# Selective-scan stage: decay factors in four SBUF buffers, y in two PSUM banks, and weights of finished stages released

## The edit

The decay factors move from two PSUM banks to four buffers in SBUF, and the decay of a slot waits for the scan of four slots before. The two banks that this frees let `y_ps` have two, one for each direction, so that the first state of a direction waits only until y of two directions before was read. To make room in SBUF, `build` nests its allocations: the weights of the earlier stages, which lived until the end, are released before `mamba`, and `await_loads` takes several loads. The instructions and their order on each engine in `mamba` stay the same.

```diff
--- before.py
+++ after.py
@@ -2051,6 +2051,7 @@
     SLOTS = 2 * NST
     RING = 8
     LAG = 4
+    DEEP = 4
     with ExitStack() as ctx:
         def sb(name, shape, dt=F32):
             return ctx.enter_context(nc.sbuf_tensor(f"G_{name}", shape, dt))
@@ -2079,8 +2080,8 @@
         c_wide = sb("c_wide", [P, 2, QUAD, COLS])
         mixed = sb("mixed", [P, COLS])
         c_rows = nc.dram_tensor("G_c_rows", [2, NST, COLS], F32).ap()
-        drive_ps, decay_ps = ps("drive_ps", [P, P // BLK, COLS]), ps("decay_ps", [P, 2, G, T])
-        y_ps, ring_ps = ps("y_ps", [P, COLS]), ps("ring_ps", [P, COLS])
+        drive_ps, decays = ps("drive_ps", [P, P // BLK, COLS]), sb("decays", [P, DEEP, G, T])
+        y_ps, ring_ps = ps("y_ps", [P, 2, COLS]), ps("ring_ps", [P, COLS])
         names = ("total_ready xc_ready sq_ready summed_sq var_ready rstd_ready xn_ready h_plus turned xp_ready conv_ready th_ready u_ready "
                  "z_ready zth_ready zg_ready low_ps low_ready dt_ps mag_ready exp_ready ln_ready positive_ready t1_ready dt_chain dt_ready du_ready "
                  "bt_ready diag_ready duT_ps duT_ready filled drive_copied decay_ready scanned weighted summed mixed_done gated_done "
@@ -2095,7 +2096,7 @@
             @block.vector
             def _(dve):
                 nc.vector.memset(xp[:], 0.0)
-                nc.vector.memset(decay_ps[:], 0.0)
+                nc.vector.memset(decays[:], 0.0)
                 nc.vector.memset(ones[:], 1.0)
                 for k, c in enumerate(DIRS):
                     for j in range(2):
@@ -2220,7 +2221,7 @@
                     dve.wait_ge(summed, (kk + 1) * NST)
                     wait_reuse(dve, out_ready, kk)
                     nc.vector.scalar_tensor_tensor(out=mixed[:, :], in0=u[:, p, k, :], scalar=S["G_D" + DIRS[k]][:, 0:1],
-                                                   in1=y_ps[:, :], op0=ALU.mult, op1=ALU.add).then_inc(mixed_done, 1)
+                                                   in1=y_ps[:, k, :], op0=ALU.mult, op1=ALU.add).then_inc(mixed_done, 1)
 
                 def add_out(k, n):
                     kk = n * 2 + k
@@ -2236,7 +2237,7 @@
                         dve.wait_ge(drive_copied, m + HALF)
                     dve.wait_ge(decay_ready, m + 1)
                     wait_reuse(dve, summed, m - RING + 1)
-                    nc.vector.tensor_tensor_scan(state[:, slot % RING, :], decay_ps[:, slot % 2, :, :].rearrange("p g t -> p (g t)"),
+                    nc.vector.tensor_tensor_scan(state[:, slot % RING, :], decays[:, slot % DEEP, :, :].rearrange("p g t -> p (g t)"),
                                                  drive[:, slot // HALF % 2, slot % HALF, :, :, :].rearrange("p g b t -> p (g b t)"),
                                                  0.0, ALU.mult, ALU.add).then_inc(scanned, 1)
 
@@ -2413,8 +2414,8 @@
                     k, s, m = slot // NST, slot % NST, n * SLOTS + slot
                     if s == 0:
                         act.wait_ge(dt_ready, n * 2 + k + 1)
-                    wait_reuse(act, scanned, m - 1)
-                    nc.scalar.activation(decay_ps[:, slot % 2, :, 1:], dt[:, k * (1 + p), :].rearrange("p (g t) -> p g t", g=G)[:, :, 1:],
+                    wait_reuse(act, scanned, m - DEEP + 1)
+                    nc.scalar.activation(decays[:, slot % DEEP, :, 1:], dt[:, k * (1 + p), :].rearrange("p (g t) -> p g t", g=G)[:, :, 1:],
                                          ACT.Exp, scale=S["G_a" + DIRS[k]][:, s:s + 1]).then_inc(decay_ready, 1)
 
                 def copy_drive(half, pair, b, n):
@@ -2564,8 +2565,8 @@
                     s, m = slot % NST, n * SLOTS + slot
                     pe.wait_ge(weighted, m + 1)
                     if s == 0:
-                        wait_reuse(pe, mixed_done, n * 2 + slot // NST)
-                    nc.tensor.matmul(y_ps[:, :], ident[:, :], state[:, slot % RING, :], start=(s == 0), stop=(s == NST - 1)).then_inc(summed, 1)
+                        wait_reuse(pe, mixed_done, n * 2 + slot // NST - 1)
+                    nc.tensor.matmul(y_ps[:, slot // NST, :], ident[:, :], state[:, slot % RING, :], start=(s == 0), stop=(s == NST - 1)).then_inc(summed, 1)
 
                 def slot(j, n, p):
                     f, l = n + 1, n + 2
@@ -2990,13 +2991,13 @@
         sp.dma_start(dst, src).then_inc(held_loaded, 16)
 
 
-def await_loads(nc, started):
-
-    loaded, count = started
+def await_loads(nc, *started):
+
     with nc.Block() as block:
         @block.sync
         def _(sp):
-            sp.wait_ge(loaded, count)
+            for loaded, count in started:
+                sp.wait_ge(loaded, count)
 
 
 def build(nc, A, out):
@@ -3004,23 +3005,30 @@
         S = {"ctx": ctx, "pending": []}
 
 
-        first, values_loaded = load_weights(nc, S, A, ["first", "A"])
-        _, early = load_weights(nc, S, A, ["L0", "C", "L1"], hold=True)
-        await_loads(nc, first)
-        column_attention(nc, S, A, values_loaded)
-        S["pending"] = []
+        first, constants = load_weights(nc, S, A, ["first"])
+        at_once, S["pending"] = S["pending"], []
         _, later = load_weights(nc, S, A, ["G", "H"], hold=True)
-        with ExitStack() as inner:
-            S["ctx"] = inner
-            _, late = load_weights(nc, S, A, ["E", "F"], hold=True)
-            await_loads(nc, early)
-            moe_layer(nc, S, "L0m", "L0", False)
-            S["pending"] = []
-            alibi_attention(nc, S, A)
-            moe_layer(nc, S, "L1m", "L1", True)
-            await_loads(nc, late)
-            periodic_attention(nc, S)
-            routed_mlp(nc, S)
+        scan_loads, S["pending"] = S["pending"], at_once
+        with ExitStack() as middle:
+            S["ctx"] = middle
+            _, early = load_weights(nc, S, A, ["L0", "C", "L1"], hold=True)
+            with ExitStack() as inner:
+                S["ctx"] = inner
+                attention, values_loaded = load_weights(nc, S, A, ["A"])
+                await_loads(nc, first, attention)
+                column_attention(nc, S, A, values_loaded)
+            S["pending"] = scan_loads
+            with ExitStack() as inner:
+                S["ctx"] = inner
+                _, late = load_weights(nc, S, A, ["E", "F"], hold=True)
+                await_loads(nc, early, constants)
+                moe_layer(nc, S, "L0m", "L0", False)
+                S["pending"] = []
+                alibi_attention(nc, S, A)
+                moe_layer(nc, S, "L1m", "L1", True)
+                await_loads(nc, late)
+                periodic_attention(nc, S)
+                routed_mlp(nc, S)
         S["ctx"] = ctx
         await_loads(nc, later)
         mamba(nc, S)
```

## The program it belongs to

```python
def _mamba(x, in_w, conv_w, conv_b, xproj_w, dt_w, dt_b, A_log, D_param, out_w):
    Bn, L, _ = x.shape
    xz = x @ in_w.T
    xin, z = jnp.split(xz, 2, axis=-1)
    ...
    xc = jax.nn.silu(conv.swapaxes(1, 2) + conv_b)
    x_dbl = xc @ xproj_w.T
    ...
    dt = jax.nn.softplus(dt_low @ dt_w.T + dt_b)
    A = -jnp.exp(A_log)

    def step(h, inps):
        dt_t, B_t, C_t, u_t = inps
        dA = jnp.exp(dt_t[:, :, None] * A)
        h = dA * h + dt_t[:, :, None] * B_t[:, None, :] * u_t[:, :, None]
        y = jnp.einsum('bdn,bn->bd', h, C_t)
        return (h, y)
    h0 = jnp.zeros((Bn, D_INNER, D_STATE), dtype=x.dtype)
    xs = (dt.swapaxes(0, 1), Bm.swapaxes(0, 1), Cm.swapaxes(0, 1), xc.swapaxes(0, 1))
    _, ys = jax.lax.scan(step, h0, xs)
    y = ys.swapaxes(0, 1) + D_param * xc
    y = y * jax.nn.silu(z)
    return y @ out_w.T
```

## Where the time went without the edit

| | |
|---|---|
| measured time, median of 3 | 4969.39 us (4961.38 to 4970.34) |
| profiled execution: its own time | 4980.0 us |
| profiled execution: span | 4978.2 us, mean granted TensorE clock 0.931 |
| busy over the span | PE 4152.3 us (83%), DVE 3307.1 (66%), ACT 2877.8 (58%), POOL 2539.2 (51%) |
| Mamba scan, first to last scan's start | 2497.9 to 4573.7 us |
| within it, 2510 to 4560 us (2050 us): busy | PE 1814.53 us, DVE 1683.48, POOL 1679.80, ACT 1531.41; granted clock 0.95 |

### One profiled run, no edit

One profiled execution on the slowest core, in us unless ns is written; L12 is line 12 of the kernel. 1 busy time (PEld: TensorE's weight loads), 2 busy tenths in 40 slices (PEclk: granted clock), 3 DMA queues, 4 the chain that ended last, 5 costly groups with the idle time before them and its releaser, 6 DMA issues. The chain is left out here.

```text
span 4978.2 us, 82280 instructions
## 1 busy us (share of the span) xinstructions
PE 4152.3 (83%) x27290; PEld 1981.6 (40%) x27290; DVE 3307.1 (66%) x4287; ACT 2877.8 (58%) x4538; POOL 2539.2 (51%) x2197
## 2 busy tenths in 40 slices
PE   5788788788888799877688898888888888987797
PEld 3466322255555322355433333333333333333232
DVE  3422666576776677565478888888888888877332
ACT  2322455466666444334477777777777777775354
POOL 7511000055555211134478888888888888887100
PEclk9999899899999899888789999999999999998899
DMA  3000100000000000000023333333333333333001
GB/s 78 14 1 0 32 0 0 4 2 2 2 2 2 1 0 0 0 0 0 18 108 132 128 135 129 128 128 129 126 128 131 133 128 136 125 130 111 0 0 34
DMA packets 79234, 293.31 MB, mean 59 GB/s; under 512 B 37386, under 2 KB 41876, under 8 KB 46100
## 3 DMA queue, kind: packets, MB, share of 16 engines
q1 hardware_dynamic: 74900, 286.16, 16.2%
q0 software_dynamic: 4096, 4.20, 0.4%
HBM read 284.04 MB, written 6.29 MB: 58 GB/s over the span
## 5 line engine op out<-in xcount | busy, mean ns | idle before, releaser
L2328 POOL TENSOR_TENSOR G_state<-G_state,G_c_wide 128x512 f32<-128x512 f32 x1024 | 1293.5, 1280 | 388.0 <-DVE G_state L2239 377.0
L2239 DVE TENSOR_TENSOR_SCAN G_state<-G_decay_ps,G_drive 128x512 f32<-128x512 f32 x1024 | 1200.3, 1206 | 138.4 <-ACT G_decay_ps L2417 137.8
L2568 PE MATMUL G_y_ps<-G_state,ident 128*128 128x512 f32 x2048 | 1106.8, 648 | 17.7 <-DVE G_mixed L2222 17.2
L2429 ACT COPY G_drive<-G_drive_ps 128x512 f32<-128x512 f32 x1024 | 597.8, 584 | 192.6 <-PE G_drive_ps L2558 110.4
L2568 PEld LDWEIGHTS G_y_ps<-G_state,ident 128*128 128x128 f32 x2048 | 351.1, 198 | 468.5 <-issue 340.2
L2558 PE MATMUL G_drive_ps<-G_diag,G_duT 32*128 32x256 f32 x4096 | 323.0, 433 | 163.9 <-ACT G_drive L2429 163.0
L2417 ACT ACTIVATE G_decay_ps<-G_dt,G_af 128x508 f32<-128x508 f32 x512 | 351.6, 687 | 117.1 <-DVE G_state L2239 87.5
L2417 ACT ACTIVATE G_decay_ps<-G_dt,G_ab 128x508 f32<-128x508 f32 x512 | 354.4, 692 | 71.9 <-DVE G_state L2239 71.9
L2558 PEld LDWEIGHTS G_drive_ps<-G_diag,G_duT 32*128 32x128 f32 x4096 | 200.0, 199 | 377.4 <-ACT G_drive L2429 359.3
L1216 POOL TENSOR_TENSOR C_e<-C_e 128x512 f32<-128x512 f32 x128 | 162.6, 1270 | 288.2 <-ACT C_e L1276 288.0
L859 DVE TENSOR_TENSOR L0m_hid<-L0m_hid,L0m_cw_ps 128x1024 f32<-128x1024 f32 x128 | 156.1, 1220 | 138.1 <-PE L0m_cw_ps L998 109.3
(11 more groups left out here) (437 smaller groups left out, 8154.1 us busy)
## 6 DMA issues: line engine op xcount, KB each, us to landing
G_c_wide<-G_c_rows SPq DMA_DIRECT2D x256, 1024.0 KB, 4.7
h<-in_positions_dram SPq DMA_DIRECT2D x1, 4096.0 KB, 13.2
out_dram<-h SPq DMA_DIRECT2D x1, 4096.0 KB, 20.7
As_rows<-in_L_tok_W_dram,A_ids POOLq DMA_INDIRECT x128, 2.5
G_c_rows<-G_low SPq DMA_DIRECT2D x64, 32.0 KB, 4.4
L_ffn_w<-in_L_ffn_W_dram SPq DMA_DIRECT2D x6, 256.0 KB
C_alibi<-in_alibi_dram SPq DMA_DIRECT2D x1, 464.0 KB, 3.1
H_w<-in_L_ffn_W_dram SPq DMA_DIRECT2D x2, 128.0 KB
```

Of the source, the lines that this page charges most:

```text
L2239: nc.vector.tensor_tensor_scan(state[:, slot % RING, :], decay_ps[:, slot % 2, :, :].rearrange("p g t -> p (g t)"), drive[:, slot // HALF ...
L2328: nc.gpsimd.tensor_tensor(here, here, c_wide[:, slot // QUAD % 2, slot % QUAD, :], ALU.mult).then_inc(weighted, 1)
L2429: nc.scalar.copy(dst, src).then_inc(drive_copied, 1)
L2568: nc.tensor.matmul(y_ps[:, :], ident[:, :], state[:, slot % RING, :], start=(s == 0), stop=(s == NST - 1)).then_inc(summed, 1)
```

## A guess before measuring

VectorE's scans and GpSimd's work, taking turns, bound the scan stage: 2437 + 394 + 27, about 2860 us, plus some 60, about 2920 against 2077 us, growing by 840. Expected 5810 us, between 5620 and 6040; chance of slower 0.92.

## Measured

Run time went up by 13.0%.

The changed kernel took 5615.01 us in the median (5611.93 to 5615.58, 4 runs) against 4969.86 us for the kernel before (4961.38 to 4972.85, 4 runs): a ratio of 1.1303, 95% interval 1.1288 to 1.1317. It is 645 us slower.

What follows compares the result with a forecast made beforehand.

Steps and rivals of the forecast that it cites:

- The mechanism: Scan stage: a scan with two SBUF inputs takes turns with GpSimd's work; stage grows from 2077 to about 2920 us.
- the price of a pair: Scan stage: one scan (1.15 us) plus one weighting (1.23 us), 2.38 us for each of 1024 slots, 2437 us.
- the sign of this: Scan stage: one centering, begun at 3544.39, ends at 3547.32, just after GpSimd's run of six ends at 3547.03.
- 394 us of GpSimd's other operations: Scan stage: GpSimd's other five operations in each of 64 half tiles, 320 x 1.23 us, add 394 us.
- 27 us of centering and normalizing: Scan stage: VectorE's centering and normalizing, already with two SBUF inputs, add 27 us to the turns.
- 60 us in which GpSimd has run dry: Scan stage: some 60 us more, an estimate, while VectorE does work that needs no turn.
- growth of 840 us: Scan stage: grows from 2077 to about 2920 us, with the decay waits hidden in that.
- The waits for the decay: Scan stage: the scan stood idle 137.8 us until ScalarE wrote a decay; the change removes these waits, hidden in the growth.
- The moved weights: Weight loads shifted by the new nesting: should cost a few us at most.

## Review

### Why the direction of the prediction was right and its size too large

**The mechanism held, and it is the main cause of the 645 us.** The prediction said that a scan with both inputs in SBUF could no longer run beside GpSimd's operations, which read SBUF too, but only by turns with them. With the decay put back in PSUM, and all the rest of the change kept, the kernel took 4974.89 us; with the decay in SBUF in the same two-buffer arrangement it took 5619.12 us. That it is GpSimd that the scan waits for, and not the SBUF operand by itself, is shown by cutting GpSimd's weighting from 512 columns to 64: with the decay in SBUF the scan's median fell from 2212 to 1271 ns, and the kernel took 4992.93 us against 4941.11 us for the same cut with the decay in PSUM. The loss of 645 us shrinks to 52 us. Turns, and not a shared rate, are shown by the 64-column weighting itself: 0.28 us from start to start without a scan, 1.20 us with one. The Trainium skill (page "SBUF — State Buffer", section "Who interferes with whom") says that a VectorE instruction with two SBUF inputs contends with a GpSimd instruction that reads SBUF, and that one with at most one SBUF input, outside VectorE's 2-port performance modes, does not; for the scan both halves agree with the traces here, at a mean of 1923 ns with two SBUF inputs and 1206 ns with one.

**The step that failed is the price of a pair.** The forecast added the times that each engine takes per instruction in a row, 1.15 us for a scan and 1.23 us for a weighting, to 2.38 us, times 1024: 2437 us. Where a scan and a weighting alternate, they start every 2.15 us, which makes 2202 us, 235 us less. Of the 0.23 us, 0.02 are a misreading: scans in a row start every 1.13 us, and 1.15 is the length of a run of three over three, the end of the last one counted in. The other 0.21 us are an overlap of neighbouring turns that the forecast put at nothing. With GpSimd's instruction at half size and at an eighth a scan added the same 0.92 us to it (0.69 us alone and 1.61 with a scan; 0.28 and 1.20) as at full size (1.23 and 2.15). The forecast had the sign of this within reach: in the kernel before, a centering is on record from 3544.39 to 3547.32 us and takes 0.424 us when nothing holds it up, so its work began 0.13 us ahead of the end, at 3547.03, that the profile gives for GpSimd's run.

**The sum with this term put right.** The forecast had 2437 us of pairs, 394 us of GpSimd's other operations, 27 us of centering and normalizing, and 60 us in which GpSimd has run dry, together about 2920 us for the stage. With 2202 us in place of 2437 it is about 2685 us; the trace has 2707. The forecast's growth of 840 us becomes 605, and the stage grew by 630. The measured 5615 us lies just below 5620 us, the low end of the stated range; the sum had no allowance for an overlap.

That the corrected sum comes within 22 us is in part luck, as not every slot is such a pair. Of 1015 weightings between 2510 and 5200 us, 555 took longer than 2.0 us, and so did 178 of GpSimd's 311 other 128x512 operations: 733 operations beside a whole scan, not 1024. At 0.21 us each they save some 154 us, an estimate; what makes up the rest of the 213 us between 2920 and 2707 was not measured term by term. The 60 us had no row behind them, and in that stretch the trace has only 21 us with neither a scan nor a GpSimd operation on record.

**That the turns set the stage is seen in the trace.** In the changed kernel, laying VectorE's scans and GpSimd's instructions over each other, at least one of the two is on record in 2669 of the stage's 2690 us. Before, it was 1972 of 2050 us, so this share by itself says little; what changed is that the two no longer work at once, as the 2.15 us per pair show. TensorE is busy for 2112 us of the 2690 and ScalarE for 1533. TensorE did not set the time: with two decay buffers in SBUF and one bank for y it was busy for 2022 us at a higher granted clock (0.87 against 0.84), and the kernel took the same time within 4 us.

**The waits for the decay were hidden, as forecast, but not removed.** The prediction had the change take away the 137.8 us in which VectorE stood idle before a scan until a decay came. They grew to 177.2 us, with four buffers in SBUF; with two in SBUF they were 207.4 us. So the deeper buffers take 30 us off these waits, and the turns with GpSimd bring more than that. Putting back two buffers and one bank for y changed the time by 4 us (5619.12 against 5615.01 us). One such wait in the changed kernel, on GpSimd, TensorE, ScalarE and VectorE:

```profile
4025.99 1.25 POOL L2315 TENSOR_TENSOR G_du<-G_dt,G_u 128x512 f32<-128x512 f32 x1
4027.21 9.41 POOL L2329 TENSOR_TENSOR G_state<-G_state,G_c_wide 128x512 f32<-128x512 f32 x6
```

```profile
4027.30 1.11 PE L2528 MATMUL G_ring_ps<-ident,G_du 128*128 128x128 f32 x4 [6.51 <-POOL G_du L2315]
```

```profile
4028.53 0.59 ACT L2411 COPY G_duT<-G_ring_ps 128x512 f32<-128x512 f32 x1 [7.06 <-PE G_ring_ps L2528]
4029.01 0.72 ACT L2418 ACTIVATE G_decays<-G_dt,G_ab 128x508 f32<-128x508 f32 x1
```

```profile
4029.76 4.39 DVE L2240 TENSOR_TENSOR_SCAN G_state<-G_decays,G_drive 128x512 f32<-128x512 f32 x2 [4.79 <-ACT G_decays L2418]
```

GpSimd, slowed by its turns, finishes `du` (the product dt * u that the driving term of later slots needs) late; TensorE turns it only then; ScalarE, which works in its written order, stands 7.06 us at the copy of it, and the next decay is behind that copy. No number of free decay buffers helps there. While VectorE stands, GpSimd works without turns: `du` takes 1.25 us, and the first three of the six weightings start 1.23 us apart. Such a gap costs little as long as GpSimd has work, and it had in 165.5 of the 177.3 us that VectorE stood before scans. That every gap comes of a late `du` was not tested.

**The moved weights cost nothing, as forecast.** With the decay back in PSUM and the new nesting of the loads kept, the ratio to the kernel before was 1.0007, 95% interval 0.9998 to 1.0017.

### What to carry to other kernels

Before an operand of a VectorE instruction with two tensor inputs moves from PSUM to SBUF, look at what GpSimd does at that time: if both engines are filled and GpSimd reads SBUF, their work adds up instead of running side by side, and here one operand in PSUM was worth 645 us. An operation already in the trace with two SBUF inputs, with its shortest duration against its median, hints at this before anything is built. Price a turn by how much one engine's start-to-start time grows beside the other, not by the sum of the two alone, and count how many operations really meet.

### What the runs showed of the hardware that was not expected

- The ends of turns overlap: a scan of 1.13 us from start to start adds only 0.92 us to a GpSimd operation, at 64 and 256 columns as at 512.
- The order of turns is not fixed. In the kernel before, the centering with two SBUF inputs waited through more than two of GpSimd's operations in a row (median 2932 ns, against 424 alone). In the changed kernel its median is 1000 ns, although GpSimd is on record in a larger share of the stage there (2385.68 of 2690 us against 1679.80 of 2050). What decides who goes next stays open.
- `rounded` (`tensor_scalar`, 128x512, one SBUF input and an SBUF output) is held up by GpSimd too: 394 ns at the shortest and 1158 ns in the mean of the changed kernel's stage, against 399 and 499 before. `var`, a `tensor_scalar` of 128x4 with one SBUF input, shows it more plainly: its median was 1031 ns in the kernel before and 169 ns in the same kernel with GpSimd's weighting cut to 64 columns. So having one SBUF input is not enough to be free of turns; the scan with one was.
- TensorE's mean granted clock in the stage fell from 0.95 to 0.84 with the same matmuls spread over more time, and their busy time rose from 1814.53 us in 2050 us to 2111.80 us in 2690. With two decay buffers in SBUF and one bank for y the granted clock was 0.87 and the time was the same within 4 us, so the clock did not set it.
